# Layer normalisations, residual sums and output projections by halves of four batches

## What was changed

Four things, each over columns 0 to 399 (half 0: batches 0 to 3) and then 400 to 799 (half 1):

- residual sum and each step of a normalisation become two instructions with semaphores of their own; the two halves of the variance lie in two banks. The matmuls on constants in `ln_pe` go from 5, 9, 3 and 8 (16 with `prep0`) to 4, 4, 2 and 3 (10);
- what reads a normalisation's result starts its half 0 on half 0;
- half 0 of an output projection leaves the place behind the attention: for the three 8-wide cross attentions its four terms stand in the last batch's score loop, one after every second chunk of four; for the three self attentions its terms stand in the last batch, part ahead of the probabilities' transposes and the rest behind them (3 and 13 terms, or 2 and 2). Half 1 stays. proj2 stays whole;
- the store of the output becomes two DMAs.

```diff
+        BY_HALF = [name for name in order if name[0] in "mvr" or name[:4] == "proj" or name in ("ff2", "h3", "g2")]
+        def half_done(ins, name, a):
+            if a:
+                ins.then_inc(sem("tile_full"), 1)
+            elif name in HI:
+                ins.then_inc(sem("half_full"), 1)
+        def half_full(eng, name, a):
+            tile_full(eng, name) if a else eng.wait_ge(sem("half_full"), HI[name] + 1)
+        def dense_part(pe, name, terms, a, lo, hi, rows=128):
+            out = tile(name, rows=rows)
+            for i in range(lo, hi):
+                lhsT, rhs = terms[i]
+                ins = pe.matmul(out[:, a, :], lhsT, rhs[:, a * HALF:(a + 1) * HALF],
+                                start=(i == 0), stop=(i == len(terms) - 1))
+                if i == len(terms) - 1:
+                    half_done(ins, name, a)
-        def dense(pe, name, terms, rows=128):
+        def dense(pe, name, terms, rows=128, first=None, second=None):
             tile_free(pe, name)
...
+            for a, ready in enumerate((first, second)):
+                if ready:
+                    pe.wait_ge(sem(ready[0]), ready[1])
+                dense_part(pe, name, terms, a, 0, len(terms), rows)
...
         def ln_pe(pe, k, src, n=None):
-            warm_tile(pe, f"m{k}", 5)
-            x_ready(pe, XN[k])
-            dense(pe, f"m{k}", [(meanw, src)])
+            warm_tile(pe, f"m{k}", 4)
+            for a in range(2):
+                pe.wait_ge(sem(x_half(k)[0]), x_half(k)[1]) if a == 0 else x_ready(pe, XN[k])
+                dense_part(pe, f"m{k}", [(meanw, src)], a, 0, 1)
             prep0(pe, n, 0)
-            warm_tile(pe, f"v{k}", 9)
-            pe.wait_ge(sem("ln_sq"), k + 1)
-            for b in range(B):
-                last = pe.matmul(tile(f"v{k}")[0:S, 0, b:b + 1], sq[:, S * b:S * b + S], meanw[:, 0:1], start=True, stop=True)
-            last.then_inc(sem("tile_full"), 1)
+            warm_tile(pe, f"v{k}", 4)
+            for a in range(2):
+                pe.wait_ge(sem("ln_sq"), 2 * k + a + 1)
+                for b in range(4):
+                    last = pe.matmul(tile(f"v{k}")[0:S, a, b:b + 1], sq[:, HALF * a + S * b:HALF * a + S * b + S],
+                                     meanw[:, 0:1], start=True, stop=True)
+                half_done(last, f"v{k}", a)
             prep0(pe, n, 1)
-            warm_tile(pe, f"r{k}", 3)
-            pe.wait_ge(sem("ln_rec"), k + 1)
...
+            warm_tile(pe, f"r{k}", 2)
+            for a in range(2):
+                pe.wait_ge(sem("ln_rec"), 2 * k + a + 1)
...
             prep0(pe, n, 2)
-            warm_tile(pe, order[TI[f"r{k}"] + 1], 8 if n is None else 16)
+            warm_tile(pe, order[TI[f"r{k}"] + 1], 3 if n is None else 10)
         def ln_act(act, k, n=None):
-            gone(act, f"m{k}")
-            act.activation(sq, xc, ACT.Square).then_inc(sem("ln_sq"), 1)
+            for a in range(2):
+                act.wait_ge(sem("ln_xc"), k + 1) if a == 0 else gone(act, f"m{k}")
+                act.activation(half(sq, a), half(xc, a), ACT.Square).then_inc(sem("ln_sq"), 1)
             prep0(act, n, 0)
-            tile_full(act, f"v{k}")
-            taken(act.activation(std[:, :], tile(f"v{k}")[0:S, 0, 0:B], ACT.Sqrt, bias=bcol("eps", S)), f"v{k}")
+            for a in range(2):
+                half_full(act, f"v{k}", a)
+                ins = act.activation(std[:, 4 * a:4 * a + 4], tile(f"v{k}")[0:S, a, 0:4], ACT.Sqrt, bias=bcol("eps", S))
+                taken(ins, f"v{k}") if a else ins.then_inc(sem("ln_std"), 1)
...
         def ln_dve(dve, k, src, dst, g, b, done, n=None):
-            tile_full(dve, f"m{k}")
-            taken(dve.tensor_tensor(halves(xc), halves(src), tile(f"m{k}"), ALU.subtract), f"m{k}")
+            for a in range(2):
+                half_full(dve, f"m{k}", a)
+                ins = dve.tensor_tensor(half(xc, a), half(src, a), tile(f"m{k}")[:, a, :], ALU.subtract)
+                taken(ins, f"m{k}") if a else ins.then_inc(sem("ln_xc"), 1)
...
+            for a in range(2):
+                half_full(dve, f"r{k}", a)
+                ins = dve.tensor_tensor(half(xc, a), half(xc, a), tile(f"r{k}")[:, a, :], ALU.mult)
+                taken(ins, f"r{k}") if a else ins.then_inc(sem("ln_mul"), 1)
+                dve.wait_ge(sem("ln_mul"), k + 1) if a == 0 else gone(dve, f"r{k}")
+                dve.tensor_scalar(half(dst, a), half(xc, a), bcol(g), bcol(b), ALU.mult, ALU.add)\
+                   .then_inc(sem(done if a else "ln_half"), 1)
...
         def add_to_x(dve, name, b, self_wait):
...
+            for a in range(2):
+                half_full(dve, name, a)
+                if self_wait and a == 0:
+                    x_ready(dve, self_wait)
+                ins = dve.scalar_tensor_tensor(half(x, a), tile(name)[:, a, :], bcol(b), half(x, a), ALU.add, ALU.add)
+                taken(ins, name) if a else ins.then_inc(sem("x_half"), 1)
...
@@ pe_iter8, in the loop over the score matmuls k
                         if g == 3 and c:
                             pe_pv8(pe, go, po, c - 1)
+                        if i == B and k % 8 == 7 and 16 <= k < 48:
+                            if k == 23:
+                                tile_free(pe, OUT8[n])
+                                wait(pe, "max_read8", B * (n + 1), UNITS)
+                            dense_part(pe, OUT8[n], out_terms(n), 0, k // 8 - 2, k // 8 - 1)
...
+        def pe_self_proj(pe, n, g, k):
+            if k == 0:
+                wait(pe, "self_exp", g, 4)
+                wait(pe, "self_v", g, 1)
+                tile_free(pe, SELF_OUT[n])
+                wait(pe, "self_out64", B // 2, 4) if n == 0 else wait(pe, "self_out8", B * (n - 1) + B // 2, 1)
+            lo, mid, hi = (0, 3, H) if n == 0 else (0, 2, 4)
+            dense_part(pe, SELF_OUT[n], self_terms(n), 0, *((lo, mid) if k == 0 else (mid, hi)))
...
@@ self_step
+                if not after:
+                    pe_self_proj(eng, n, g, 0)
                 pe_turn(eng, n, g, st)
+                if not after:
+                    pe_self_proj(eng, n, g, 1)
...
+        def out_proj8(pe, n):
+            wait(pe, "on8", B * (n + 1), 1)
+            dense_part(pe, OUT8[n], out_terms(n), 1, 0, 4)
...
@@ the store
-            x_ready(sp, 13)
-            sp.dma_start(out_d[:, :], x[:, :]).then_inc(sem("out_stored"), 16)
+            for a in range(2):
+                sp.wait_ge(sem("x_half"), len(XI)) if a == 0 else x_ready(sp, 13)
+                sp.dma_start(half(out_d, a), half(x, a)).then_inc(sem("out_stored"), 16)
...
@@ TensorE's program (two of nine places)
-            warm_tile(pe, "proj1", 6)
             wait(pe, "self_out64", B, 4)
-            dense(pe, "proj1", [(WB1[:, h, :], BIG[:, h, :]) for h in range(H)])
+            dense_part(pe, "proj1", self_terms(0), 1, 0, H)
             ln_pe(pe, 1, x)
-            pe.wait_ge(sem("y_ready"), 2)
             for h in range(H):
-                dense(pe, f"q64_{h}", [(WA2[:, h, 0:C], y)], rows=C)
+                dense(pe, f"q64_{h}", [(WA2[:, h, 0:C], y)], rows=C, first=y_half(1), second=("y_ready", 2))
...
-            wait(pe, "on8", 3 * B, 1)
-            dense(pe, "proj6", out_terms(2))
+            out_proj8(pe, 2)
             ln_pe(pe, 8, x)
```

More of the change, by code:

```diff
@@ L266, in x_ready, with half, x_half, y_half @@
                 eng.wait_ge(sem("x_normed"), X_BY[:count].count(None))
+        def half(ap, a):
+            return ap[:, HALF * a:HALF * (a + 1)]
         def halves(ap):
             return ap.rearrange("p (a n) -> p a n", a=2)
-        def dense(pe, name, terms, rows=128):
-            tile_free(pe, name)
[L274 to L278, removed]
-            last.then_inc(sem("tile_full"), 1)
+        BY_HALF = [name for name in order if name[0] in "mvr" or name[:4] == "proj" or name in ("ff2", "h3", "g2")]
+        HI = {name: i for i, name in enumerate(BY_HALF)}
+        XI = {name: i for i, name in enumerate([name for name in X_BY if name])}
+        def half_done(ins, name, a):
[14 more added lines that the diff above has]
+        def dense(pe, name, terms, rows=128, first=None, second=None):
+            tile_free(pe, name)
+            for a, ready in enumerate((first, second)):
+                if ready:
+                    pe.wait_ge(sem(ready[0]), ready[1])
+                dense_part(pe, name, terms, a, 0, len(terms), rows)
+        def x_half(k):
+            name = X_BY[XN[k] - 1]
+            return ("x_half", XI[name] + 1) if name else ("ln_half", k)
+        def y_half(k):
+            return ("ln_half", k + 1)
         def warm(pe, bank, times):
@@ L302, in ln_pe @@
-            for b in range(B):
-                last = pe.matmul(tile(f"v{k}")[0:S, 0, b:b + 1], sq[:, S * b:S * b + S], meanw[:, 0:1], start=True, stop=True)
-            last.then_inc(sem("tile_full"), 1)
-            prep0(pe, n, 1)
-            warm_tile(pe, f"r{k}", 3)
-            pe.wait_ge(sem("ln_rec"), k + 1)
```

(94 more changed lines are left out.)

## The computation

```python
# layer 0
x = cross_attention(x, ctx, heads=16, d_head=8) @ Wo + bo + x
# layer 1 (d_head 64)
x = x + self_attention(layer_norm(x)) @ wo1 + bo1
x = x + cross_attention(layer_norm(x), ctx) @ wo2 + bo2
lin, gate = split(layer_norm(x) @ w_ff1 + b_ff1)
x = x + lin * gelu(gate) @ w_ff2 + b_ff2
# layer 2 (d_head 8)
x = layer_norm(x + self_attention(x) @ w_so + b_so)
x = layer_norm(x + cross_attention(x, ctx) @ w_co + b_co)
x = layer_norm(x + relu(relu(x @ w1 + b1) @ w2 + b2) @ w3 + b3)
# layer 3 (d_head 8, causal and padding masks)
x = x + masked_self_attention(layer_norm(x)) @ proj_w + proj_b
x = x + masked_cross_attention(layer_norm(x), ctx) @ out_w + out_b
x = x + gelu(layer_norm(x) @ mlp1_w + mlp1_b) @ mlp2_w + mlp2_b

def layer_norm(h, g, b):
    m = mean(h, -1)
    return (h - m) * rsqrt(mean((h - m) ** 2, -1) + 1e-5) * g + b
```

## Baseline

| | before |
|---|---|
| median of three runs | 2363.33 us (2354.19 to 2373.39) |
| profiled execution, its own time | 2353.76 us |
| its span in the trace | 2351.8 us |
| mean granted TensorE clock | 0.973 |
| TensorE matmuls busy (PE) | 2206.1 us, 94% |
| TensorE weight loads busy (PEld) | 1553.8 us, 66% |
| VectorE busy (DVE) | 1339.6 us, 57% |
| ScalarE busy (ACT) | 1265.0 us, 54% |
| GpSimd busy (POOL) | 393.7 us, 17% |
| chain that ended last: PE, DVE, ACT, DMA | 82%, 7%, 4%, 3% |

### Its profile

One profiled execution on the slowest core, in us unless ns is written; L12 is line 12 of the kernel. 1 busy time (PEld: TensorE's weight loads), 2 busy tenths in 40 slices (PEclk: granted clock), 3 DMA queues, 4 the chain that ended last, 5 costly groups with the idle time before them and its releaser, 6 DMA issues.

```text
span 2351.8 us, 40950 instructions
## 1 busy us (share of the span) xinstructions
PE 2206.1 (94%) x15960; PEld 1553.8 (66%) x15960; DVE 1339.6 (57%) x2494; ACT 1265.0 (54%) x3426; POOL 393.7 (17%) x340
## 2 busy tenths in 40 slices
PE   6999998889999999999999888999999888999998
PEld 4666665556788888888876555666656656666655
DVE  5666660342777777777761447666722437666650
ACT  1465654651666666666651813565550551565653
POOL 5001000122122112111001750101000453001000
PEclk9999999999999999999999989999989989999999
DMA  4323212001000000000001023224100004242300
GB/s 99 76 64 81 49 39 86 1 1 29 20 21 11 21 10 21 11 11 11 1 1 48 1 57 80 64 53 91 39 1 31 1 10 96 49 88 58 74 15 8
DMA packets 20941, 90.04 MB, mean 38 GB/s; under 512 B 5866, under 2 KB 6414, under 8 KB 20366
## 3 DMA queue, kind: packets, MB, share of 16 engines
q1 hardware_dynamic: 20494, 87.25, 15.3%
q0 software_dynamic: 256, 0.19, 0.0%
HBM read 33.33 MB, written 0.41 MB: 14 GB/s over the span
## 4 chain that ended last, share of the span: by engine, by line
PE 82%; DVE 7%; ACT 4%; DMA 3%; issue 2%; SPq 1%; POOL 1%; ACTq 0%; DVEq 0%; POOLq 0%
PE PS L511 11%; PE PS L894 10%; PE PS L905 10%; PE PS L543 9%; PE PS L277 9%; PE PS L419 8%; PE PS L879 6%; PE PS L284 3%; PE PS L450 3%; PE PS L431 3%; DVE mx L601 2%; PE PS L422 2%; PE PS L686 2%; ACT Pe L767 1%; PE PS L702 1%
## 5 line engine op out<-in xcount | busy, mean ns | idle before, releaser
L601 DVE TENSOR_REDUCE mx<-PS 128x1 f32<-128x482 f32 (+1 forms) x936 | 568.0, 650 | 259.9 <-PE PS L419 186.1
L566 ACT ACTIVATE PT<-PS 128x400 f32<-128x400 f32 (+1 forms) x1152 | 507.3, 508 | 336.8 <-PE PS L511 336.3
L419 PE MATMUL PS<-Kcat,Qbd 128*128 128x482 f32 (+1 forms) x864 | 378.4, 453 | 16.6 <-DMA Kcat<-kl 8.4
L511 PE MATMUL PS<-Qbd,Kcat 128*128 128x400 f32 (+1 forms) x1152 | 379.9, 378 | 11.9 <-ACT PT L566 11.6
L944 DVE TENSOR_REDUCE mx<-PS 100x1 f32<-100x482 f32 (+1 forms) x384 | 252.6, 658 | 152.1 <-PE PS L894 152.1
L925 ACT ACTIVATE P<-PS,shift 100x482 f32<-100x482 f32 (+1 forms) x384 | 254.2, 662 | 137.8 <-DVE shift L949 106.8
L511 PEld LDWEIGHTS PS<-Qbd,Kcat 128*128 128x128 f32 (+1 forms) x1152 | 212.7, 187 | 113.1 <-ACT PT L566 79.8
L543 PE MATMUL PS<-PT,Vaug 128*32 128x200 f32 (+1 forms) x4608 | 257.7, 341 | 0.0
L932 ACT ACTIVATE Ph<-PS 128x400 fp32r<-128x400 f32 (+1 forms) x384 | 192.5, 501 | 67.5 <-PE PS L879 67.5
L419 PEld LDWEIGHTS PS<-Kcat,Qbd 128*128 128x128 f32 x864 | 163.6, 194 | 89.5 <-DVE mx L601 36.7
L954 DVE TENSOR_TENSOR Pl<-PS,Ph 128x400 fp32r<-128x400 f32 (+1 forms) x384 | 216.6, 564 | 8.5 <-ACT Ph L932 8.5
(11 more groups left out here) (146 smaller groups left out, 2907.6 us busy)
## 6 DMA issues: line engine op xcount, KB each, us to landing
Kcat<-kh SPq DMA_DIRECT2D x192, 180.5 KB, 3.9
Kcat<-kl SPq DMA_DIRECT2D x96, 180.5 KB, 5.2
ctxT<-in_ctxT SPq DMA_DIRECT2D x24, 541.5 KB, 4.2
raw<-in_ctxN SPq DMA_DIRECT2D x8, 576.0 KB, 3.7
raw<-in_ctxT SPq DMA_DIRECT2D x8, 541.5 KB, 4.1
WF<-in_wf SPq DMA_DIRECT2D x1, 4096.0 KB, 12.6
W<-in_w SPq DMA_DIRECT2D x1, 2688.0 KB, 9.7
W<-in_w SPq DMA_DIRECT2D x1, 1664.0 KB, 6.9
```

Source lines behind the costliest of these rows:

```text
L419: last = pe.matmul(out, Qbd[r][:, t // 3, q0:q0 + 128], Kcat[r][:, t // 3, part], start=True, stop=True)
L511: pe.matmul(PS[0:TC[c], 4 + k % 3, 0:GQ], Kcat[po][:, g, TO[c]:TO[c] + TC[c]], Qbd[po][:, g, :], start=True, stop=True).then_inc(sem("st8" ...
L566: act.activation(PT[0:TC[c], c % 2, GQ * g:GQ * (g + 1)], PS[0:TC[c], 4 + k % 3, 0:GQ], ACT.Exp, scale=S8).then_inc(sem("exp8"), 1)
L601: dve.tensor_reduce(mx8[0:rows, u // 3, u % 3:u % 3 + 1], PS[0:rows, u % 3, 0:MC[u % 3]], AX.X, ALU.max).then_inc(sem("max_read8"), 1)
```

## Measured

The edit saved 1.2% of the run time.

The changed kernel takes 2333.95 us (median of five runs, 2331.90 to 2337.69), the kernel before 2363.33 us (five runs beside them, 2354.19 to 2373.39). The ratio is 0.988, with a 95% interval of 0.9842 to 0.9917: 19.6 to 37.3 us less on 2363.33.

What follows compares the result with a forecast made beforehand. It took one serial chain of output projections, residual sums and nine normalisations as the bound. Savings of 20 + 3 + 6 + 5 + 1 = 35 us, 32 kept, gave 2331 us, 8 times in 10 between 2312 and 2354.

Steps and rivals of the forecast that it cites:

- Normalisations, sums and store, predicted 21 us: Halving these steps for overlap: six normalisations at 3 us, two at 1 us, plus 1 us for final sum and store.
- 3 us each at six normalisations: Subtract, variance and broadcast overlap by half, saving 2.2 us; with sum and final scaling, 3 us per normalisation.
- Number 0 brings nothing: First normalisation: its saving is hidden behind a weight load that starts when x is complete.
- One microsecond saved at each of the two normalisations with key projections: Before two cross attentions, work starting beside the scaling stretches it, to 4.29 us once; so only 1 us saved each.
- Self attentions' projections, predicted 9 us: Half 0 moved into the last batch saves 3 us after the 64-wide self attention, about 3 at each other.
- Cross attentions' projections, predicted 5 us: 3.66 leave the end and 2 come back, three times: Three cross attentions' last batch, TensorE already busy 21.10 of 24.00 us: moved terms save 5 us in all.
- The way to the other side: with fewer fillers the clock falls after each normalisation, 2372 us: About 260 records after normalisations take 0.46 us, not 0.34: costs 31 us plus 10 in chains; no own chance given.

## Looking back

### Why the prediction was right in the sum and wrong in its parts

The main cause of the 28 us is the overlap of halves in the residual sums, the normalisations and what reads them, together with the cut of the filler matmuls (matmuls on constants that stand in TensorE's waits) that the halves allow. With the projections left whole and all the rest changed, the kernel took 2344.94 us against 2363.66: 18.4 us. With only the projections changed it took 2356.40: 7.6 us. About 9 us of the gain hang on the filler counts, since the changed kernel with the old counts took 2343.59 us, not 2333.95; the cut alone, on whole steps, made the kernel 0.32% slower. Below, the normalisations have the numbers 0 to 8; 3 and 7 are the two with key projections between their steps.

- *Normalisations, sums and store, predicted 21 us.* Measured 18.4 (12.8 to 24.1) for that part alone, so the size held, but not its distribution. The prediction took 3 us each at six normalisations (1, 2, 4, 5, 6 and 8). From the end of the residual sum to the last scaling, number 8 went from 9.67 to 8.18 us and numbers 2, 4, 5 and 6 got shorter by 1.8, 1.0, 2.3 and 3.6 us, while number 1 got 0.5 us longer: 9.7 us for the 18. A half costs more than half: 0.57 us for a product over 400 columns where 800 take 0.99, 0.49 for a scaling where the whole takes 0.70. The root's table load of 1.28 us does not halve at all. Number 0 brings nothing, as predicted: a weight load of 12.51 us that starts when x is complete stands behind it. Since numbers 3 and 7 lost what the others gained, the nine stretches together are only 0.9 us shorter in the changed kernel (102.97 to 102.09). The rest of the 18.4 must lie around them: a sum's end comes about 0.4 us earlier behind its projection, a reader begins on the first half, and some comes back behind number 3. That it is made up of these is argued, not shown, and that the sum of wrong parts came out near the forecast is partly luck.
- *One microsecond saved at each of the two normalisations with key projections.* This step failed in sign: both took 4.9 us longer (16.99 to 21.9). GpSimd fills a buffer there, three fills of 5 us one after another, and each scaling on VectorE lasted until the fill under way had ended. Where the last scaling met the second fill the normalisation took 17.0 us, where it met the third 21.9. The whole scaling of before met the second; of two halves the first met the second fill and the other the third. With the scaling on ScalarE, which ended the hold, normalisation 7 took 16.4 us. The clock was low there too (0.61 and 0.69, where it had been 0.90), but the halves with the old filler counts took 21.86 us in number 7 at a clock of 0.92. A low clock can bring about the same with whole steps: with only the projections changed, number 3 had a clock of 0.61, its one scaling began so late that it met the third fill, and it took 21.96 us. Behind number 3 of the changed kernel 4.1 us came back by the first output of the cross attention, behind number 7 nothing, although behind both the first cast of the queries no longer met a fill (2.62 and 2.48 us before, 0.58 after). The like happened at normalisation 1, which a GpSimd subtraction of 3.23 us now meets: its first scaling takes 2.77 us.
- *Self attentions' projections, predicted 9 us.* With the projections alone the marks from the last batch but one to the residual sum moved by 4.5, 3.0 and 3.1 us, so each term was about right.
- *Cross attentions' projections, predicted 5 us: 3.66 leave the end and 2 come back, three times.* This step failed in both terms. Only 1.62 us left the end, since the first records behind the wait run at the clock's low level whether eight or sixteen follow (5.70 us for 8, 7.32 for 16). And 2.6 us or a little more came back, at least 0.65 for each of the four terms, because TensorE had no wait there that they could fill: its wait of 0.29 us for ScalarE in each chunk stayed. With the projections alone the three places gave +2.2, +0.1 and +0.1 us.
- *The way to the other side: with fewer fillers the clock falls after each normalisation, 2372 us.* It didn't come so: 0.963 to 0.966 in the changed kernel's runs, 0.963 to 0.971 in the later runs of the kernel before. Part of it is real. In normalisations 0, 4 and 8 of the changed kernel the clock was 0.81, 0.81 and 0.88, and 1.00 with the old counts; still they were shorter with the new ones (8.71, 8.69 and 8.18 us, not 9.05, 8.89 and 8.89). On whole steps the cut brought the clock to 0.950 to 0.960 and the kernel to 0.32% more.

So the parts came to 18.4 + 7.6 = 26 us by the runs where 21 + 14 = 35 were added up and 32 kept, against 28 for the whole. The prediction also took the overlap of halves as given; about 9 us of it hang on filler counts that it looked at as a risk to the clock alone. Which microsecond belongs to which stage isn't settled beyond the places named: single traces of one kernel differ by several us from stage to stage.

### What to carry to other kernels

Halving a serial chain pays by what the second half no longer waits for; count the steps that don't halve (a table load, an instruction's fixed part) and cut filler work to the new waits in the same change, since fillers sized for whole steps stand in the way of halves. Before work is moved into "waits" of a busy stage, read one period of that stage: if the engine's idle gap ends on another engine and is shorter than the work, the period can grow by the whole of it, as it did here (0.65 us on 2.31). And look at what GpSimd does while VectorE works from SBUF to SBUF: what counts is behind which GpSimd instruction the last of the VectorE instructions ends, and of two halves the second can meet one more than the whole did.

### What the runs showed of the hardware that was not expected

- A scaling from SBUF to SBUF on VectorE (0.49 us) beside GpSimd's fill of 32 x 5776 elements ended as the fill under way did, after 2.11 to 4.57 us, in each of four cases; ScalarE's form of it took 0.72 us beside the same fill.
- The granted clock varies from run to run of one program on one core: in one set of runs of the kernel before from 0.963 to 0.971, and the time with it, from 2374 to 2357 us. The first trace, at 0.973, lay 10 us beside the median.
